# A changed opening of an attention-and-experts kernel: loads in one queue, normalisation factors in a group of four and a group of seven, rows scaled by GpSimd

## The chip, the cores and the metric

The kernel runs on one core of one Trainium2 chip. Its five engines run side by side, each through its own list of instructions in order, and wait for each other only through semaphores. TensorE (PE) multiplies and transposes, VectorE (DVE), ScalarE (ACT) and GpSimd (POOL) work element by element, and SyncE (SP) issues most of the transfers. The metric is the device time of one execution in microseconds (us). Before the change it was 407.39 us, the median of three executions (407.34 to 408.42).

## What is computed

The input is x with 1354 rows of 256 numbers, and a 1354 x 1354 matrix adj. First comes one attention layer over the normalised rows, then a layer of 8 experts of which each row uses its best two:

```python
xn = layernorm(x)
q, k, v = xn @ Wq.T + bq, xn @ Wk.T + bk, xn @ Wv.T + bv
x = x + softmax(q @ k.T / 16 + adj + adj) @ v
xn2 = layernorm(x)
probs = softmax(xn2 @ router_w + router_b)        # the two largest are kept as gates
h = xn2 @ w1[e] + b1[e]
y[e] = (silu(h @ wg[e] + bg[e]) * (h @ wv[e] + bv[e])) @ w2[e] + b2[e]
x = x + sum over the two chosen e of gate[e] * y[e]
```

Everything is in 32-bit floating point. A layernorm row needs its mean and one over the root of its variance; these two numbers are called the factors of a row below.

## The kernel before

The 1354 rows are 11 tiles of 128 rows (the last has 74). To keep the precision on TensorE, an operand is split into a high part (`_hi`, a rounded copy, written by ScalarE) and a low part (`_lo`, the remainder, written by VectorE or GpSimd), and a product is three matmuls: high by low, low by high, high by high. `product` (L1007) is that helper; nearly all matmuls carry its line, L1010.

The part that the change touches is the opening, some 43 of 407 us. It runs so:

- Loads. SP issues x in three groups of 4, 4 and 3 tiles (L431, L434), then b1, and waits for the weights Wk and Wq (`wqk_in`, L437) before it issues the expert matrices. ScalarE issues Wv, the two bias rows, Wk and Wq (L792 to L796).
- Weights on TensorE. Wv is turned (L1020), the biases are turned (L1025), and Wq and Wk are multiplied into one matrix `wqk` (L1031, which waits for both loads).
- Factors. VectorE takes the statistics of tiles 0 to 7 (`statistics`, L1403 and L1407), makes a rough inverse root (`rough_factors`, L1412 and L1414) and refines it in 14 steps (`finish_factors`, L374 to L379), all 8 tiles at once. The factors of tiles 8 to 10 come later; VectorE does their statistics and rough root, GpSimd the 14 steps.
- Rows. ScalarE scales tiles 0 and 1 (L801), GpSimd tiles 2 to 10 (L633), into `xn2_all`.
- The tile loop. For each tile t TensorE turns tile t+2 (`transpose_x`, L1055), then multiplies tile t with Wv (`value_rows`, L1092; six matmuls of 258 columns). ScalarE and VectorE split the turned tile (`x_hi` L807, `x_rest` L1426) and keep the value rows (`v_part` L812, `v_rows` L1419 and L1421). After tile 2 the first expert matrix w1 is turned (`turn_w1`, L1064), after tiles 3, 7 and 10 come the queries of a group of tiles (`queries`, two halves of six matmuls of 512 columns). `wqk_lo` (L1485) is the low half of `wqk`; the second half of `turn_w1` waits for it, since it writes over the bank from which `wqk_lo` is read.
- After tile 3 ScalarE has a burst in its list: the copy of a whole expert matrix (`matrix_hi(0)`, the 128x2048 form of L742), the two query copies (`keep_q`, L820), and `q_part` (the copy qs_hi). The next `x_hi` stands behind it.

Behind the opening come 11 attention tiles with the preparation of the experts' matrices beside them, and then the experts, 29 blocks of rows. All lists are written out in order by hand; no scheduler moves anything.

Of the kernel before, what the change touches and what calls it, by code (L numbers as in the profile page):

```python
# [47 lines left out]
def attention_then_top2_experts(  # L48
# [33 lines left out]
    FIRST = 2  # L82

    FACTORS = [(0, 2 * PER), (2 * PER, TILES - 2 * PER)]
# [9 lines left out]
    with ExitStack() as ctx:  # L94
# [87 lines left out]
        bk_turned = keep.place("bk_turned", [P, KD, 2])  # L182
# [106 lines left out]
        x_in = [sem(f"x_in{g}") for g in range(len(GROUPS))]  # L289
# [6 lines left out]
        rough1, newton1, factors_done = sem("rough1"), sem("newton1"), sem("factors_done")  # L296
# [65 lines left out]
        def finish_factors(wait_ge, engine, g, queue):  # L362

            mean, _, var, y, tmp, shift = factors_of(g)
            count = 14 * g

            def step(ins):
                nonlocal count
                count += 1
                ins.then_inc(newton1, 1)  # L370
                wait_ge(newton1, count)
            wait_ge(rough1, 2 * g + 2)
            for _ in range(3):
                step(engine.tensor_tensor(tmp, y, y, ALU.mult))  # L374
                step(engine.tensor_tensor(tmp, tmp, var, ALU.mult))
                step(engine.tensor_scalar(tmp, tmp, -0.5, 1.5, ALU.mult, ALU.add))
                step(engine.tensor_tensor(y, tmp, y, ALU.mult))
            step(engine.tensor_tensor(tmp, mean, y, ALU.mult))
            step(engine.tensor_scalar(shift, tmp, -1.0, None, ALU.mult))  # L379
            queue.sem_inc(factors_done)  # L380
# [11 lines left out]
        def _(sp):  # L392
# [36 lines left out]
            for g, (t0, n) in enumerate(GROUPS):  # L429
                whole = n if t0 + n < TILES else n - 1  # L430
                sp.dma_start(x1[:, t0:t0 + whole, :],  # L431
                             x[t0 * P:(t0 + whole) * P, :].rearrange("(t p) d -> p t d", p=P)
                             ).then_inc(x_in[g], 16)
# [3 lines left out]
            sp.wait_ge(wqk_in, 32)  # L437
# [119 lines left out]
        def _(pool):  # L557
# [35 lines left out]
            def add_bv(t):  # L593

                w = width(t)
                if t < FIRST:
                    pool.wait_ge(xn_done, t + 1)
                else:
                    pool.wait_ge(xn_last_done, t - FIRST + 1)
# [31 lines left out]
            def x_rows(t):  # L631
                w = width(t)
                G.tensor_scalar(xn2_all[:w, t, :], x1[:w, t, :], rs[:w, 1, t:t + 1], rs[:w, 3, t:t + 1],  # L633
                                ALU.mult, ALU.add).then_inc(xn_last_done, 1)
# [1228 lines left out]
```

## Time and profile before

| | |
|---|---|
| median of three executions | 407.39 us |
| the profiled execution's own time | 409.27 us |
| its span, first to last instruction | 407.5 us |
| TensorE busy | 382.1 us (94%) |
| VectorE busy | 301.9 us (74%) |
| GpSimd busy | 271.6 us (67%) |
| ScalarE busy | 177.5 us (44%) |
| granted TensorE clock, mean | 0.984 |

The profile is of one execution. The span leaves out 1.8 us that lie before the first and after the last instruction. A row of the timeline gives the start, the length and the engine of an instruction, then its line, what it writes and what it reads; a bracket at its end tells how long the engine had been idle and whose work ended the wait. SPq and ACTq are transfers being issued. PEclk is the granted share of TensorE's full clock of 2.4 GHz, so 0.50 is 1.2 GHz.

### The profile page before, as it was taken

How to read it: one execution, taken by the hardware profiler on the slowest of the kernel's cores; microseconds unless marked ns; L12 is line 12 of the kernel's file. 1: busy time of each engine (PE TensorE's matmuls, PEld its weight loads, DVE VectorE, ACT ScalarE, POOL GpSimd, SP SyncE). 2: the span in 40 equal slices, each digit the busy share in tenths (PEclk: the TensorE clock that was granted, in tenths of full speed). 3: DMA queues.
4: the chain of work that ended last, by engine and by line, in shares of the span. 5: the costliest groups of instructions: out<-in, count | busy, mean ns of one | idle time of the engine just before them, and what ended most of it. 6: DMA issues, size and time to landing. Idle time of an engine off the chain costs nothing.

```text
span 407.5 us, 7941 instructions
## 1 busy us (share of the span) xinstructions
PE 382.1 (94%) x2273; PEld 330.8 (81%) x2273; DVE 301.9 (74%) x730; ACT 177.5 (44%) x312; POOL 271.6 (67%) x308
## 2 busy tenths in 40 slices
PE   1999989989999999999999999999999999999990
PEld 0788879868898998988988877788888888888890
DVE  4777867978596896886988688777758576667663
ACT  1375494526535545455265446553222223333320
POOL 4643867993665966858659771699997750677770
PEclk9999999989999999999999999999999999999996
DMA  6880659758598697697685996887874722322255
GB/s 215 271 295 35 208 161 385 251 184 274 170 325 242 206 325 239 234 303 229 244 273 176 388 368 217 285 273 264 264 285 136 282 93 67 93 90 66 65 157 163
DMA packets 54006, 89.65 MB, mean 220 GB/s; under 512 B 4130, under 2 KB 34274, under 8 KB 52940
## 3 DMA queue, kind: packets, MB, share of 16 engines
q1 hardware_dynamic: 43432, 75.64, 55.7%
q10 hardware_dynamic: 8420, 7.72, 6.0%
q0 software_dynamic: 2112, 5.77, 4.7%
q8 instruction: 21, 0.34, 0.3%
q14 instruction: 21, 0.17, 0.1%
HBM read 56.24 MB, written 32.88 MB: 219 GB/s over the span
## 4 chain that ended last, share of the span: by engine, by line
PE 81%; DVE 9%; issue 4%; POOL 2%; DMA 1%; ACT 1%; ACTq 0%; DVEq 0%; POOLq 0%
PE ps L1320 30%; PE ps L1010 29%; PE ps L1214 6%; PE ps L1363 3%; PE ps L1216 3%; PE ps L1162 3%; DVE acc L1444 2%; PE ps L1295 2%; PE ps L1064 1%; DMA bias_rows<-in_L_gnn_bq 1%; PE ps L1172 1%; DVE probs L1601 1%; PE ps L1070 1%; PE ps L1071 1%; POOL expert_rows L627 1%
## 5 line engine op out<-in xcount | busy, mean ns | idle before, releaser
L603 POOL TENSOR_TENSOR lo<-raw,hi 128x512 fp32r<-128x512 f32 x60 | 78.3, 1336 | 54.9 <-DVE acc L1444 50.4
L1320 PE MATMUL ps<-weights,bT_hi 128*128 (+1 forms) x232 | 72.5, 393 | 0.0
L1010 PE MATMUL ps<-hi,w1T_lo 128*128 128x512 f32 x128 | 52.9, 413 | 1.1 <-DVE w1T_lo L1385 1.0
L1010 PE MATMUL ps<-hi,w1T_hi 128*128 128x512 f32 x128 | 50.9, 398 | 0.0
L1010 PE MATMUL ps<-lo,w1T_hi 128*128 128x512 f32 x128 | 50.6, 395 | 0.0
L1320 PE MATMUL ps<-weights,bT_lo 128*128 (+1 forms) x116 | 48.5, 418 | 1.5 <-issue 1.5
L1320 PEld LDWEIGHTS ps<-weights,bT_hi 128*128 128x128 f32 x232 | 43.7, 189 | 7.5
L1214 PE MATMUL ps<-v,pT_hi 128*128 128x256 f32 (+3 forms) x242 | 44.9, 287 | 0.7 <-DVE pT_lo L1385 0.7
L1444 DVE SCALAR_TENSOR_TENSOR acc<-raw,b1T,acc 128x512 f32<-128x512 f32 x48 | 42.0, 874 | 1.5
L1320 PE MATMUL ps<-weights,gT_hi 128*128 (+1 forms) x232 | 42.6, 281 | 0.0
L742 ACT ACTIVATE bT_hi<-ps 128x256 fp32r<-128x256 f32 x29 | 11.1, 383 | 69.7 <-PE ps L1295 43.9
L731 POOL DMA_INDIRECT picked<-expert_out,ypos_i x22 | 21.5, 975 | 25.0 <-DMA expert_out<-ysum 21.8
L742 ACT ACTIVATE ring<-ps 128x512 f32<-128x512 f32 x28 | 16.7, 596 | 48.2 <-PE ps L1010 44.8
L1214 PEld LDWEIGHTS ps<-v,pT_hi 128*128 128x128 f32 (+3 forms) x242 | 36.9, 187 | 0.9 <-DVE pT_lo L1385 0.9
L1803 DVE TENSOR_TENSOR ps<-ps,bias 128x512 f32<-128x512 f32 x29 | 20.3, 700 | 22.2 <-PE ps L1320 19.2
L1320 PEld LDWEIGHTS ps<-weights,gT_hi 128*128 128x128 f32 x232 | 35.7, 189 | 0.0
L1320 PE MATMUL ps<-weights,gT_lo 128*128 (+1 forms) x116 | 35.0, 302 | 0.1
L1216 PE MATMUL ps<-v,pT_lo 128*128 128x256 f32 (+3 forms) x121 | 34.2, 283 | 0.0
L1385 DVE TENSOR_TENSOR pT_lo<-ps,pT_hi 128x512 fp32r<-128x512 f32 (+5 forms) x44 | 20.3, 502 | 16.8 <-ACT pT_hi L742 16.8
L688 POOL TENSOR_TENSOR weights<-landed,weights 128x2048 fp32r<-128x2048 f32 x7 | 32.3, 4615 | 0.4
L742 ACT ACTIVATE hi<-raw 128x2048 fp32r<-128x2048 f32 x16 | 30.4, 1899 | 0.0
L1010 PEld LDWEIGHTS ps<-hi,w1T_lo 128*128 128x128 f32 x128 | 24.5, 191 | 6.0 <-DVE w1T_lo L1385 1.3
(227 smaller groups left out, 961.5 us busy)
## 6 DMA issues: line engine op xcount, KB each, us to landing
expert_rows<-zeros SPq DMA_DIRECT2D x11, 1024.0 KB, 10.5
raw<-in_L_ffn_wg SPq DMA_DIRECT2D x8, 1024.0 KB, 6.7
raw<-in_L_ffn_wv SPq DMA_DIRECT2D x8, 1024.0 KB, 7.3
products<-ring SPq DMA_DIRECT2D x28, 256.0 KB, 6.3
landed<-products SPq DMA_DIRECT2D x7, 1024.0 KB, 8.0
adj_sb<-in_adj SPq DMA_DIRECT2D x10, 677.0 KB
bias<-biases SPq DMA_DIRECT2D x8, 640.0 KB, 5.7
w1raw<-in_L_ffn_w SPq DMA_DIRECT2D x8, 512.0 KB, 5.5
```

The costliest lines, as they stand in the source:

```text
L603: G.tensor_tensor(lo[j % RAWS][:, k, :], raw[j % RAWS][:, k, :], r32(hi[j % HIS][:, k, :]), ALU.subtract).then_inc(m_lo, 1)
L688: G.tensor_tensor(weights[:, e % SLOTS, AT_LO:AT_LO + C_SIZE], landed[:, e % SLOTS, AT_LO:AT_LO + C_SIZE], r32(weights[:, e % SLOTS, AT_HI ...
L731: pool.indirect_dma_start(out=picked[:, t, k, :], out_offset=None, in_=ys, in_offset=bass.IndirectOffsetOnAxis(ap=ypos_i[:, t, k:k + 1], a ...
L742: return nc.scalar.activation(o, i, ACT.Copy)
L1010: last = nc.tensor.matmul(o, a, b, start=begins and n == 0, stop=ends and n == len(m) - 1)
L1162: last = nc.tensor.transpose(ps[:w, 3 + c % 2, (k - k0) * P:(k - k0) * P + n], probs[:n, k * P:k * P + w], ident[:n, :n])
L1214: nc.tensor.matmul(ps[:n, MIX, 0:D], pT[0][:w, k, :n], v[:w, k, i, :], start=k == 0 and i == 1, stop=False)
L1216: last = nc.tensor.matmul(ps[:n, MIX, 0:D], pT[1][:w, k, :n], v[:w, k, 0, :], start=False, stop=k == TILES - 1)
L1320: last = nc.tensor.matmul(o, stationary[i][:, k, :], part(e, ats[j] + k * width, width), start=n == 0, stop=n == len(m) - 1)
L1385: return V.tensor_tensor(o, a, b, ALU.subtract)
L1444: V.scalar_tensor_tensor(acc[j % ACCS][:, :], buf[:, k, :], b1T[:, e * KH + k:e * KH + k + 1], first_row[:, :] if k == 0 else acc[j % ACCS ...
L1803: V.tensor_tensor(ps[:, BANK_G[s % 2], :], ps[:, BANK_G[s % 2], :], bias_part(e_gu, 0), ALU.add).then_inc(g_sum, 1)
```

## The change

Loads. All first loads now go through SP in the order x tiles 0 and 1, x tiles 2 and 3, Wv, Wk, Wq, x tiles 4 to 7, x tiles 8 to 10, b1. SP no longer waits for the weights before it goes on to the expert matrices. ScalarE issues the two bias rows alone.

The rows below are the head of SP's list before the change (x_49 is x, raw the experts' matrices):

```order
L431 DMA x_49<-in_x 128x4x256 x2
L431 DMA x_49<-in_x 128x2x256
L434 DMA x_49<-in_x 74x256
L435 DMA b1rows<-in_L_ffn_b 32x128
L405 DMA w1raw<-in_L_ffn_w 128x2x512 [waits wqk_in]
L410 DMA raw_113<-in_L_ffn_wg 128x4x512
```

and these after it:

```order
L418 DMA x_49<-in_x 128x2x256 x2
L424 DMA wv_raw<-in_L_gnn_Wv 128x2x256
L425 DMA wk_raw<-in_L_gnn_Wk 128x2x256
L426 DMA wq_raw<-in_L_gnn_Wq 128x2x256
L418 DMA x_49<-in_x 128x4x256
L418 DMA x_49<-in_x 128x2x256
L429 DMA x_49<-in_x 74x256
L430 DMA b1rows<-in_L_ffn_b 32x128
L391 DMA w1raw<-in_L_ffn_w 128x2x512
L396 DMA raw_112<-in_L_ffn_wg 128x4x512
```

The three weights moved in front of tiles 4 to 10, and the wait for them is gone.

Factors. The first group is tiles 0 to 3 and the second tiles 4 to 10. For the first group VectorE has 10 refining steps in place of 14 (half of the variance is negated beforehand, and two operations are one); for the second GpSimd has 12. The statistics of tiles 8 to 10, all seven aggregates and the rough root of the second group now stand inside the tile loop, behind the value rows of tile 0. `wqk_lo` moved from ahead of the loop to behind the value rows of tile 1.

The rows below are VectorE's list before the change, from the low halves of the first two turned tiles on:

```order
L1385 TENSOR_TENSOR xT_lo<-ps,xT_hi 128x2x128 [waits xT_hi] x2
L1480 COPY bqk_sum<-ps 128x1 [waits small_mm]
L1481 TENSOR_SCALAR bq_turned<-ps 128x2
L1385 TENSOR_TENSOR wqk_lo<-ps,wqk_hi 128x512 [waits wqk_hi,cleared,small_done]
L1385 TENSOR_TENSOR xT_lo<-ps,xT_hi 128x2x128 [waits xT_hi]
L1419 TENSOR_SCALAR row_add<-ps,bqk_sum 128x1 [waits v_hi]
L1385 TENSOR_TENSOR v<-ps,v 128x256
```

and these the list after it, from the value rows of tile 0 (the first two rows) to `wqk_lo`:

```order
L1445 TENSOR_SCALAR row_add<-ps,bqk_sum 128x1 [waits v_hi]
L1396 TENSOR_TENSOR v<-ps,v 128x256
L1415 BN_STATS stats<-x_49 128x6 [waits x_in3]
L1415 BN_STATS stats<-x_49 128x6
L1415 BN_STATS stats<-x_49 74x6
L1422 BN_AGGR mv<-stats 128x2 [waits stat_done,mv_done]
L1422 BN_AGGR mv<-stats 128x2 [waits stat_done] x5
L1422 BN_AGGR mv<-stats 74x2 [waits stat_done]
L1425 TENSOR_SCALAR rs<-mv 128x7 [waits mv_done]
L1427 TENSOR_SCALAR rs<-rs 128x7 [waits rough1]
L1396 TENSOR_TENSOR xT_lo<-ps,xT_hi 128x2x128 [waits xT_hi]
L1445 TENSOR_SCALAR row_add<-ps,bqk_sum 128x1 [waits v_hi]
```

Behind the last of these rows stand the value rows of tile 1 and then `wqk_lo`, which was the fourth row before.

TensorE. The biases are turned before Wv. Tiles 4 and 5 are turned only between the two halves of the first queries, no longer after the value rows of tiles 1 and 2. Both halves of `turn_w1` now wait for `wqk_lo`. The rows below are the list before, from the last matmul of the value rows of tile 2 (w1raw is the expert matrix that is turned):

```order
L1010 MATMUL ps<-wvT_hi,xT_hi 128x258
L1064 MATMUL ps<-ident,w1raw 128x128 [waits w1_in]
L1064 MATMUL ps<-ident,w1raw 128x128 x3
L1064 MATMUL ps<-ident,w1raw 128x128 [waits wqk_lo]
L1064 MATMUL ps<-ident,w1raw 128x128 x3
L1055 MATMUL ps<-ident,xn_all 128x128 [waits xT_lo,xn_last_done]
L1055 MATMUL ps<-ident,xn_all 128x128
L1010 MATMUL ps<-wvT_hi,xT_lo 128x258 [waits v_lo,xT_lo]
```

and these the same place after:

```order
L1020 MATMUL ps<-wvT_hi,xT_hi 128x258
L1072 MATMUL ps<-ident,w1raw 128x128 [waits w1_in,wqk_lo]
L1072 MATMUL ps<-ident,w1raw 128x128 x7
L1020 MATMUL ps<-wvT_hi,xT_lo 128x258 [waits v_lo,xT_lo]
L1020 MATMUL ps<-wvT_lo,xT_hi 128x258
```

The wait for `wqk_lo` moved up by four matmuls, and the turning of tile 5 left this place.

Rows. GpSimd scales tiles 0, 2 and 3 and later 4 to 10, by subtracting the mean and multiplying; ScalarE scales tile 1 alone. GpSimd also takes over the small product `bqk_each`, which the bias matmuls on TensorE wait for, and ScalarE the two copies of the turned biases. The core of the diff:

```diff
-    FACTORS = [(0, 2 * PER), (2 * PER, TILES - 2 * PER)]
+    LOADS = [(0, PER // 2), (PER // 2, PER - PER // 2)] + GROUPS[1:]
+    FACTORS = [(0, PER), (PER, TILES - PER)]
...
+            load_x(0)
+            load_x(1)
+            sp.dma_start(wv_raw[:, :, :], Wv.rearrange("(k p) d -> p k d", p=P)).then_inc(wv_in, 16)
+            sp.dma_start(wk_raw[:, :, 0:D], Wk.rearrange("(k p) d -> p k d", p=P)).then_inc(wqk_in, 16)
+            sp.dma_start(wq_raw[:, :, :], Wq.rearrange("(k p) d -> p k d", p=P)).then_inc(wqk_in, 16)
+            load_x(2)
+            load_x(3)
...
-            sp.wait_ge(wqk_in, 32)
...
+                G.tensor_scalar(xn2_all[:w, t, :], x1[:w, t, :], mv[:w, t, 0:1], rs[:w, 1, t:t + 1],
+                                ALU.subtract, ALU.mult).then_inc(xn_last_done, 1)
...
+                for _ in range(3):
+                    step(G.tensor_tensor(tmp, y, half, ALU.mult))
+                    step(G.tensor_tensor(tmp, tmp, y, ALU.mult))
+                    step(G.tensor_scalar(tmp, tmp, 1.5, None, ALU.add))
+                    step(G.tensor_tensor(y, tmp, y, ALU.mult))
...
             pool.wait_ge(consts, 15)
-            pool.wait_ge(factors_done, 1)
-            for t in range(FIRST, 2 * PER):
+            pool.wait_ge(cleared, 7)
+            G.tensor_tensor(bqk_each[:, :], bqk[:, 0, :], wk_raw[:, :, D], ALU.mult).then_inc(bqk_mult, 1)
+            pool.wait_ge(newton1, ROWS_SCALED)
+            for t in (0, *range(2, PER)):
                 x_rows(t)
...
+            group_rows(1)
...
             for t in range(TILES):
-                if t + 2 < TILES:
+                if t + 2 < PER or PER <= t < TILES - 2:
                     x_hi(t + 2)
                 v_part(t)
+                if t == 0:
+                    act.wait_ge(wvT_lo, 3)
+                    copy(wqk[0][:, :, :], ps[:, 4:7:2, 0:D]).then_inc(wqk_hi, 1)
+                if t == PER - 1:
+                    x_hi(PER)
+                    x_hi(PER + 1)
...
                 if t == 2:
+                    pe.wait_ge(wqk_lo, 1)
                     turn_w1(0, 0, 5)
-                    pe.wait_ge(wqk_lo, 1)
                     turn_w1(0, 1, 4)
                 if t == 3:
-                    queries(0)
+                    queries(0, range(1))
+                    transpose_x(PER)
+                    transpose_x(PER + 1)
+                    queries(0, range(1, KD))
...
+                for i in range(3):
+                    V.tensor_tensor(tmp, y, half, ALU.mult).then_inc(newton1, 1)
+                    dve.wait_ge(newton1, 3 * i + 1)
+                    V.tensor_tensor(tmp, tmp, y, ALU.mult).then_inc(newton1, 1)
+                    dve.wait_ge(newton1, 3 * i + 2)
+                    V.scalar_tensor_tensor(y, tmp, 1.5, y, ALU.add, ALU.mult).then_inc(newton1, 1)
+                    dve.wait_ge(newton1, 3 * i + 3)
+                V.scalar_tensor_tensor(shift, y, -1.0, mean, ALU.mult, ALU.mult).then_inc(newton1, 1)
...
             for t in range(TILES):
-                if t + 2 < TILES:
+                if t + 2 < PER or PER <= t < TILES - 2:
                     x_rest(t + 2)
                 v_rows(t)
+                if t == 0:
+                    statistics(3)
+                    rough_factors(1)
+                if t == 1:
+                    dve.wait_ge(wqk_hi, 1)
+                    sub(wqk[1][:, :, :], ps[:, 4:7:2, 0:D], r32(wqk[0][:, :, :])).then_inc(wqk_lo, 1)
+                if t == PER - 1:
+                    x_rest(PER)
+                    x_rest(PER + 1)
```

## Rows read from the trace of the kernel before

**Rows 1.** The page: the chain that ended last, by engine.
```profile
PE 81%; DVE 9%; issue 4%; POOL 2%; DMA 1%; ACT 1%; ACTq 0%; DVEq 0%; POOLq 0%
```

**Rows 2.** Chain of waits in the opening: start us, length us, what.
```profile
9.15 0.18 DVE rs L1412
...
12.21 0.19 DVE rs L379
...
37.17 4.97 PE ps L1010 x30
```

**Rows 3.** Timeline, TensorE's first work and SP's issues of x.
```profile
0.80 1.55 SPq L431 DMA_DIRECT2D x<-in_x  x3
...
10.38 3.81 PE L1031 MATMUL ps<-wk_raw,wq_raw 128*128 128x258 f32 x8 [3.19 <-DMA wq_raw<-in_L_gnn_Wq]
...
15.55 0.61 PE L1039 MATMUL ps<-bqk_each,ones_f 128*128 128x1 f32 x4 [0.51 <-DVE bqk_each L1473]
...
17.18 0.36 PE L1010 MATMUL ps<-wvT_hi,xT_lo 128*128 128x258 f32 x1
```

**Rows 4.** Transfers: name, queue, KB, us to landing; stretches: busy times, PEclk, DMA share, GB/s.
```profile
wv_raw<-in_L_gnn_Wv ACTq DMA_DIRECT2D x1, 256.0 KB, 4.2
...
2.00:6.00 4.00, 0.86 (x4) 0.71 (x4) 0.68 (x3) 1.28 (x1) 2.92 (x15) 1.00 0.92 319
...
10.00:10.50 0.50, 0.12 (x1) 0.12 (x1) 0.43 (x3) 0.00 (x0) 0.00 (x0) 1.00 0.01 2
```

**Rows 5.** Timeline, VectorE and GpSimd between 13 and 22 us.
```profile
13.14 1.06 DVE L1403 BATCH_NORM_STATS2 stats<-x 128x6 f32<-128x256 f32 x3
...
14.12 0.29 DVE L1407 BATCH_NORM_AGGREGATE mv<-stats 128x2 f32<-128x6 f32 x3
...
14.86 0.50 DVE L1390 TENSOR_SCALAR rs<-rs 128x3 int32<-128x3 int32 x1
...
15.84 0.19 POOL L374 TENSOR_TENSOR rs<-rs 128x3 f32<-128x3 f32 x1
...
17.30 0.69 DVE L1385 TENSOR_TENSOR wqk_lo<-ps,wqk_hi 128x512 fp32r<-128x512 f32 x1
...
18.75 0.41 DVE L1385 TENSOR_TENSOR v<-ps,v 128x256 fp32r<-128x256 f32 x1
...
19.90 1.63 POOL L633 TENSOR_SCALAR xn_all<-x,rs 128x256 f32<-128x256 f32 x3 [0.21 <-POOLq L380]
```

**Rows 6.** Timeline, TensorE and ScalarE from the turning of w1 to tile 8.
```profile
5.14 1.08 PE L1020 MATMUL ps<-ident,wv_raw 128*128 128x128 f32 x4 [5.14 <-POOL up_to L590]
...
21.39 1.41 PE L1064 MATMUL ps<-ident,w1raw 128*128 128x128 f32 x8
...
23.58 0.39 PE L1010 MATMUL ps<-xT_hi,wqk_lo 128*128 128x512 f32 x1
23.81 0.39 PE L1010 MATMUL ps<-xT_lo,wqk_hi 128*128 128x512 f32 x1
...
24.06 1.91 ACT L742 ACTIVATE hi<-raw 128x2048 fp32r<-128x2048 f32 x1
...
27.62 0.37 ACT L742 ACTIVATE xT_hi<-ps 128x256 fp32r<-128x256 f32 x1
...
28.59 0.41 PE L1055 MATMUL ps<-ident,xn_all 128*128 128x128 f32 x2 [0.17 <-DVE xT_lo L1385]
...
50.73 1.04 PE L1064 MATMUL ps<-ident,w1raw 128*128 128x128 f32 x8
```

**Rows 7.** Stretches: busy us and count on PE, PEld, DVE, ACT, POOL; PEclk; DMA share; GB/s.
```profile
18.70:22.10 3.40, 3.40 (x18) 3.40 (x18) 1.92 (x8) 1.54 (x4) 2.37 (x7) 0.50 1.02 403
...
28.60:42.00 13.40, 13.27 (x73) 11.04 (x74) 9.91 (x23) 6.70 (x13) 5.16 (x5) 1.00 0.30 110
83.60:87.00 3.40, 1.90 (x13) 1.62 (x13) 3.33 (x8) 2.00 (x3) 3.36 (x3) 1.00 0.23 28
87.00:90.40 3.40, 3.40 (x10) 2.62 (x8) 1.99 (x6) 0.56 (x2) 3.40 (x4) 0.50 0.86 324
```

More of the change, by code:

```diff
@@ L287, in attention_then_top2_experts @@
         ys = nc.dram_tensor("expert_out", [BLOCKS * P, D], F32, kind="Internal").ap()
-        x_in = [sem(f"x_in{g}") for g in range(len(GROUPS))]
+        x_in = [sem(f"x_in{i}") for i in range(len(LOADS))]
         wv_in, wqk_in, bq_in = sem("wv_in"), sem("wqk_in"), sem("bq_in")
@@ L360, in factors_of, with rows_ready @@
             return [mv[:, t0:t0 + n, 0], mv[:, t0:t0 + n, 1]] + [rs[:, i, t0:t0 + n] for i in range(4)]
[L362 to L380, printed above, removed]
+        ROWS_SCALED = 9
+        def rows_ready(wait_ge, t):
+            if t == 1:
+                wait_ge(xn_done, 1)
+            else:
+                wait_ge(xn_last_done, max(t, 1))
         def store_result(engine, t0, t1):
@@ L595, in add_bv @@
                 w = width(t)
[L596 to L599, printed above, removed]
+                rows_ready(pool.wait_ge, t)
                 G.tensor_tensor(x1[:w, t, :], x1[:w, t, :], bv_row[:w, :], ALU.add).then_inc(bv_added, 1)
@@ L632, in x_rows, with group_rows, step @@
                 w = width(t)
[L633 to L634 removed]
+                G.tensor_scalar(xn2_all[:w, t, :], x1[:w, t, :], mv[:w, t, 0:1], rs[:w, 1, t:t + 1],
+                                ALU.subtract, ALU.mult).then_inc(xn_last_done, 1)
+            def group_rows(g):
+                _, _, half, y, tmp, _ = factors_of(g)
+                count = ROWS_SCALED + 1
+                def step(ins):
+                    nonlocal count
+                    count += 1
+                    ins.then_inc(newton1, 1)
+                    pool.wait_ge(newton1, count)
+                pool.wait_ge(rough1, 2 * g + 2)
+                for _ in range(3):
[3 more added lines that the diff above has]
+                    step(G.tensor_tensor(y, tmp, y, ALU.mult))
+                t0, n = FACTORS[g]
+                for t in range(t0, t0 + n):
+                    x_rows(t)
             pool.wait_ge(consts, 15)
[L637 to L638 removed]
+            pool.wait_ge(cleared, 7)
+            G.tensor_tensor(bqk_each[:, :], bqk[:, 0, :], wk_raw[:, :, D], ALU.mult).then_inc(bqk_mult, 1)
+            pool.wait_ge(newton1, ROWS_SCALED)
+            for t in (0, *range(2, PER)):
                 x_rows(t)
[L640 to L643 removed]
+            group_rows(1)
             pool.wait_ge(m_hi, 1)
@@ L825, in _ @@
             load_first_row(0)
-            for t in range(FIRST):
-                x_rows(t)
-            act.wait_ge(small_done, 1)
-            copy(wvT[0][:, :, D:VW], bk_turned[:, :, :]).then_inc(wvT_hi, 1)
-            act.wait_ge(wqk_mm, 1)
-            copy(wqk[0][:, :, :], ps[:, 4:7:2, 0:D]).then_inc(wqk_hi, 1)
+            x_rows(1)
             x_hi(0)
@@ L1094, in value_rows, with queries @@
                          for k in range(KD)]).then_inc(v_mm, 1)
-            def queries(g):
+            def queries(g, parts=range(KD)):
                 t0, n = GROUPS[g]
                 cols = slice(t0 * P, min(N, (t0 + n) * P))
-                for m in range(KD):
+                for m in parts:
                     if g > 0:
@@ L1397, in _, with statistics, rough_factors @@
             V.memset(wk_raw[:, :, D + 1], 0.0).then_inc(cleared, 1)
-            def statistics(g):
-                t0, n = GROUPS[g]
-                dve.wait_ge(x_in[g], 16 if t0 + n < TILES else 32)
+            def statistics(i):
+                t0, n = LOADS[i]
+                dve.wait_ge(x_in[i], 16 if t0 + n < TILES else 32)
                 for t in range(t0, t0 + n):
                     V.bn_stats(stats[:width(t), t, :], x1[:width(t), t, :]).then_inc(stat_done, 1)
+            def rough_factors(g):
+                t0, n = FACTORS[g]
                 dve.wait_ge(mv_done, t0 + 1)
```

76 lines of the change are left out of this document (33 added, 43 removed).

## The prediction

> **What bounds the kernel now.** I read the chain of waits first, then the opening's timeline engine by engine, then the stretches with their clock. The chain gives TensorE 81% [rows 1], so a microsecond of TensorE's waiting in the opening is a microsecond of the kernel if nothing later swallows it. Nothing does: from 28.6 to 42.0 TensorE is busy 13.27 of 13.40 us [rows 7], the chain runs through its matmuls there [rows 2], and each later stage waits for results of that one. So I look for the last place in the opening where TensorE waits for something else. It is at 28.59: the turning of tile 8 waits for the low half of tile 6, whose high half ScalarE copies only at 27.62, because its burst (whole matrix, two query copies, qs_hi) began at 24.06 [rows 6]. From the start of the burst to TensorE at 28.59 are 4.53 us that the change doesn't touch. **What the change is worth is how much earlier that burst starts**, and the burst starts when everything ahead of it in ScalarE's list is done.
>
> **The change, step by step.** All times are of the profiled execution.
>
> Loads. Ahead of Wq's last byte now stand five loads of 262,144 B, 1.31 MB. From 2.0 to 6.0 us the engines moved 319 GB/s, 1.28 MB, and the rest takes 0.1 more: 6.1. In the old trace 2 GB/s is all that moved after 10.0, and the product of the weights starts at 10.38 [rows 3, 4], so I add 0.35 for the signal and get 6.5. The bounds: 6.1 without that delay, and 7.1 if the fifth issue (0.80 and four times 0.52, from three issues in 1.55) takes as long as Wv's load, 4.2 us [rows 3, 4]. So Wq gains 3.9 us, between 3.3 and 4.3.
>
> First factors. The same rate gives tiles 0 to 3 at 2.0 + 1.65 + 0.35 = 4.0 us. Two statistics (0.35 each, from three in 1.06) and four aggregates (0.10 each) [rows 5] bring 5.1; two rough and ten refining steps at 0.206 (16 steps from 9.15 to 12.44, where the last of the old group ends with its signal) [rows 2] add 2.5: 7.6. GpSimd's first row takes 0.54 [rows 5], so tile 0 is ready at about 8.4. TensorE is in the product of the weights until 6.5 + 3.81 = 10.3 [rows 3]. All of the shorter refining and the move of tile 0 to GpSimd is therefore hidden behind that product, with 1.9 us to spare; without that cover it would cost the same 0.54 that a row takes. The bias rows, ScalarE's two small copies and GpSimd's `bqk_each` lie ahead of the product too. That removes the 0.51 us that TensorE waited at 15.55 [rows 3].
>
> Value rows of tile 0. They started 6.80 us after the product; without the 0.51 it is 6.3. So 6.5 + 6.3 = 12.8 against 17.18 [rows 3]: 4.4 us early.
>
> The new wait. VectorE had the remainder of value row 0 done at 18.75 + 0.41, 1.98 us after TensorE began that row [rows 3, 5]; now 14.8. Then comes what was moved there: three statistics 1.06, seven aggregates 0.68, two rough steps. Those took 0.18 each in one place and 0.50 in the other [rows 2, 5]; I take 0.5 for both, with 0.4 and 1.0 as ends. That is 2.2 us: 17.0. Behind them stand the low half of tile 3 (0.41, as a row of v), the value rows of tile 1 (0.2 and 0.41) and `wqk_lo` (0.69): 18.7. TensorE in the meantime has 18 matmuls of 258 columns (0.117 each, from 0.23 for 512 columns [rows 6]), one pair of transposes and b1 (0.4): it is done at 15.3 and then waits 3.4 us for `wqk_lo`, at the turning of w1. Queued behind that wait are the value rows of tile 3 and the queries, and ScalarE's burst waits for them. Before, the turning of w1 started at 21.39; 2.7 of the 4.4 us are left.
>
> To the burst. Eight transposes 1.04 [rows 6], six value matmuls 0.70, six query matmuls 1.40, four transposes 0.52, and 0.4 to the end of ScalarE's second copy: 18.7 + 4.1 = 22.8 against 24.06. Before, only transposes of one tile and value rows lay between; now half the queries and tile 4 do as well. That leaves 1.25 us, if TensorE runs at its full clock from 18.7 on.
>
> GpSimd's part is covered: the rough root is there at 17.0, twelve steps at 0.275 (fourteen between 15.84 and 19.69) and one row make 20.8 [rows 5], and TensorE wants tile 4 only at 21.9. If each step took 0.1 more, the cover would be gone. Tiles 4 to 7 are 1.84 MB into the queue, 8.1 us by the same rate, and tiles 8 to 10 end with the last byte, 10.4 as before; they are wanted at 8.6 and 14.8. The unblocked loads of the experts' matrices cost and bring nothing: w1 is wanted at 18.7 and the first matrix at 22.8, and they stand in the queue behind everything urgent.
>
> The clock. From 18.7 to 22.1 the old trace shows 0.50, 1.2 GHz, with TensorE busy throughout [rows 7]; half of 3.4 us, 1.7, is what such a stretch costs when it lies on work, and nothing when it lies on a wait. The other place where it fell, 87.0, comes after a stretch in which TensorE was busy only 1.90 of 3.40 us [rows 7]. In the new opening the wait of 3.4 us invites it. Part will lie on the wait itself, part on the work behind. Between 0 and 1.7 I take 0.65, a little under half, since the wait is as long as the stretch. The Trainium skill says in "TensorE: Matmul & The Clock Gate", section "HAM oscillation — how this bites in real kernels", that waits between bursts drop TensorE to half rate and that the drop is paid again at every such wait. The trace agrees at 87.0; by that rule every wait that the change adds would bring its own stretch, and the time would be that of the slower rival below, where by a clock that stays up it would be 407.39 - 1.25 = 406.1.
>
> **The sum.** 1.25 - 0.65 = 0.6 us gained: 409.27 becomes 408.7, and in terms of the median, 407.39, it is 406.8. What is late next is the burst itself: TensorE finishes the value rows of tile 5 at 22.4 + 1.40 + 0.52 + 1.40 = 25.7 and then waits for tile 6 until 22.8 + 4.53 = 27.3 or a little later, where before it waited 0.17 us. So of 4.4 us won by the loads, the new wait at `wqk_lo` and ScalarE's burst give back all but 0.6.
>
> **Rivals.**
>
> *Slower: two lower-clock stretches on work.* The waits at 15.3 and at 25.7 each leave TensorE about half idle for a while, as before 87.0 [rows 7]. If the lower level then lies wholly on the work up to the burst, and again on the gap-free work from 28 us on, that is 1.25 - 1.7 - 1.7 = 2.15 us lost: 409.5. It decides from the point where both lie on work; one alone gives 0.45 lost, which can't be told from no change. For it: both waits are as bad as the one that preceded 87.0. Against it: 26.4 to 42 had no such stretch before, and a part usually falls on idle time.
>
> *Faster: the product of the weights runs at the higher level.* In the old trace four transposes of Wv took 1.08 us, where eight take 1.04 at full clock and 1.41 at 0.50 [rows 6], though their clock column reads full, as all early rows do. So TensorE may be slow there without the column telling, and the product's 3.81 us with it. In the new order it follows Wv at once, not 4 us later, and could speed up within; that halves it, 1.9 us. VectorE then allows 1.8 of them (its statistics of tiles 4 to 7 end at about 10). 1.8 + 0.6 gives 405.0. Against it: the product itself is what would have to raise the level.
>
> *The loads don't come as ordered.* If one queue brings Wq only at 7.1, everything up to the burst is 0.6 later and the gain is gone: 407.4. For it: the old trace shows no stretch in which SP alone carried the opening. Against it: SP's issues are 0.52 us apart, closer than the 0.82 us that 262,144 B take at 319 GB/s.
>
> **How the numbers follow.** About 0.3%, 1.2 us, is what a measurement of this kernel can tell from no change. My forecast (406.8, its own range 405.8 to 407.8) has 0.45 and the late loads 0.10; both stay within that. The faster rival has 0.31 (below 406.2). The slower one has 0.14 (above 408.6). The range that I give, 404.9 to 408.9, takes in the faster rival's time and leaves out the ends of both. So faster 0.31, the same 0.55, slower 0.14.
>
> **What would show it.** In the new profile the product of the weights should start at 6.5 (6.1 to 7.1) and the value rows of tile 0 at about 12.8. The turning of w1 should show an idle time of some 3 us, ended by `wqk_lo`, at 18.7. ScalarE's 128x2048 copy should start near 23.4, and the turning of tile 8 should have waited 1.5 to 2 us at about 28. I am wrong if the product takes much less than 3.8 us, if the wait at `wqk_lo` is under 1.5 us, if GpSimd's row of tile 4 is what TensorE waits for, or if a stretch at 0.50 lies between 28 and 42.

## The result and the profile after

The changed kernel took **414.09 us** (median of 4 runs, 412.94 to 414.6) against 407.37 us for the kernel before in the same comparison: a ratio of **1.0164**, with a 95% interval from 1.0125 to 1.0204. It is about 6.7 us slower, and the forecast was 406.8 us. A second comparison later gave 1.0116 (1.0070 to 1.0162). Single runs of one kernel lie some microseconds apart, so the intervals are what to read. The two profiled executions lie only 3.7 us apart (spans of 407.5 and 411.2 us): that of before took 409.27 us, 1.9 more than its median. A difference read from the two traces is therefore not the difference of the medians.

The page of the changed kernel, parts 1 and 4: busy time of each engine with its share of the span of 411.2 us, and the chain that ended last, by engine [rows 1].

```profile
PE 383.0 (93%) x2273; PEld 331.5 (81%) x2273; DVE 304.3 (74%) x723; ACT 177.7 (43%) x312; POOL 279.8 (68%) x308
...
PE 79%; DVE 9%; issue 4%; ACT 2%; DMA 2%; POOL 2%; SPq 1%; DVEq 0%; ACTq 0%; POOLq 0%
```

One number stands out. GpSimd was busy 271.6 us on the page of before and is busy 279.8 us here, though it executes 308 instructions in both. So some of its instructions take longer. The chain of waits (start us, length us, what) says where TensorE pays [rows 2].

```profile
29.20 4.02 DVE acc L1470
33.23 0.35 DVE xT_lo L1396
33.58 0.14 issue
33.71 0.66 PE ps L1063 x2
34.37 8.66 PE ps L1020 x30
...
43.16 4.99 PE ps L1020 x30
...
260.70 2.85 PE ps L1331 x12
...
391.97 4.19 PE ps L1331 x24
```

The last row of [rows 2], the second thirty matmuls, stood at 37.17; its counterpart here stands at 43.16. **6.0 us are lost by then, in the first 43 us.** In these two executions the later stages give back 1.8 of it: the first expert's twelve matmuls began at 255.84 in the old chain and begin 4.9 later here, the last twenty-four began at 387.75 and begin 4.2 later. The first thirty took 6.53 us (from 30.50 on) and take 8.66. Ahead of them stands something that is not in the old chain at all: 4.02 us of one VectorE instruction, L1470, the bias gather (`acc = raw * b1T + acc`).

The timeline of the changed kernel shows it beside GpSimd and TensorE (start us, length us, engine, line, operation, shapes, count; in brackets the idle time just before and what ended it) [rows 3, 5, 6].

```profile
7.63 3.68 POOL L624 TENSOR_SCALAR xn_all<-x,mv,rs 128x256 f32<-128x256 f32 x3 [2.23 <-DVE rs L1438]
...
7.95 3.81 PE L1041 MATMUL ps<-wk_raw,wq_raw 128*128 128x258 f32 x8 [0.84 <-DMA wq_raw<-in_L_gnn_Wq]
...
13.66 0.37 PE L1020 MATMUL ps<-wvT_hi,xT_lo 128*128 128x258 f32 x1
...
18.94 1.97 PE L1072 MATMUL ps<-ident,w1raw 128*128 128x128 f32 x8 [2.19 <-DVE wqk_lo L1396]
...
21.21 9.02 POOL L624 TENSOR_SCALAR xn_all<-x,mv,rs 128x256 f32<-128x256 f32 x7
...
24.50 1.92 ACT L751 ACTIVATE hi<-raw 128x2048 fp32r<-128x2048 f32 x1
...
25.97 0.75 DVE L1470 SCALAR_TENSOR_TENSOR acc<-raw,b1T,acc 128x512 f32<-128x512 f32 x1
...
28.89 0.41 PE L1063 MATMUL ps<-ident,xn_all 128*128 128x128 f32 x2 [1.46 <-DVE xT_lo L1396]
...
29.12 4.11 DVE L1470 SCALAR_TENSOR_TENSOR acc<-raw,b1T,acc 128x512 f32<-128x512 f32 x1
...
30.20 2.48 POOL L594 TENSOR_TENSOR lo<-raw,hi 128x512 fp32r<-128x512 f32 x2
...
33.15 0.41 DVE L1396 TENSOR_TENSOR xT_lo<-ps,xT_hi 128x256 fp32r<-128x256 f32 x1
...
33.71 0.66 PE L1063 MATMUL ps<-ident,xn_all 128*128 128x128 f32 x2 [3.39 <-DVE xT_lo L1396]
```

The same three places in the kernel before, GpSimd's first two chunks, the third gather and the turning of tile 9:

```profile
26.05 2.89 POOL L603 TENSOR_TENSOR lo<-raw,hi 128x512 fp32r<-128x512 f32 x2 [4.52 <-ACT hi L742]
...
28.82 0.74 DVE L1444 SCALAR_TENSOR_TENSOR acc<-raw,b1T,acc 128x512 f32<-128x512 f32 x1
...
30.05 0.41 PE L1055 MATMUL ps<-ident,xn_all 128*128 128x128 f32 x2
```

Read the GpSimd rows first. Three rows (tiles 0, 2, 3) take 3.68 us, seven take 9.02: 1.22 to 1.23 us each, apart from one of 1.77 that runs beside a gather, where the old form took 1.63 for three [rows 5]. So GpSimd scales rows until 30.2 us. Its next work, two chunks of the remainder of matrix 0 (L594), has been ready by then and follows without a gap until 30.20 + 2.48 = 32.68; before, GpSimd stood idle for 4.52 us ahead of these chunks and was through with them at 28.94. Now VectorE: the gather at 25.97 takes 0.75 us, the same instruction at 29.12 takes 4.11 and ends at 33.23, 0.55 after GpSimd's gapless stretch. Behind it in VectorE's list is the low half of tile 7 (33.15), and for that TensorE waits 3.39 us at the turning of tile 9 (33.71).

Stretches of the same trace, columns as in [rows 7]:

```profile
2.00:6.00 4.00, 0.23 (x1) 0.18 (x2) 2.27 (x12) 1.21 (x3) 3.13 (x16) 1.00 0.93 283
6.00:8.00 2.00, 1.16 (x5) 0.76 (x5) 1.68 (x10) 0.83 (x2) 0.36 (x1) 1.00 0.92 277
...
18.90:22.30 3.40, 3.36 (x15) 3.36 (x16) 1.92 (x5) 1.26 (x3) 2.71 (x9) 0.50 0.28 47
29.10:32.50 3.40, 1.17 (x8) 0.79 (x6) 3.40 (x2) 0.78 (x3) 3.40 (x3) 1.00 0.19 69
32.50:39.30 6.80, 5.59 (x17) 4.71 (x18) 5.94 (x13) 3.66 (x5) 4.42 (x4) 0.50 0.00 0
```

In the stretch in which TensorE waited it was busy 1.17 of 3.40 us, and VectorE and GpSimd all of it. Then the granted clock is 0.50, the level of 1.2 GHz, for 6.8 us, of which the first 1.2 still lie on the wait and the rest on work without a gap. The 6.0 us therefore split as follows: TensorE reaches tile 8 0.3 later (28.89 against 28.59); from there to tile 9 it takes 4.82 and not 1.46, 3.4 more, which is the wait of 3.39; the first thirty matmuls cost 8.66 - 6.53 = 2.1 more, and the turning of tile 9, at the lower clock, 0.2.

### The profile page after: what moved, and what is told of

The parts are those of the page before. It is cut to its first block, busy times and chain, and to the rows that moved or that the text cites. A ratio compares the mean times of both kernels' runs of the same rounds, so it can differ in the third digit from the quotient of the medians.

```text
span 411.2 us, 7931 instructions
## 1 busy us (share of the span) xinstructions
PE 383.0 (93%) x2273; PEld 331.5 (81%) x2273; DVE 304.3 (74%) x723; ACT 177.7 (43%) x312; POOL 279.8 (68%) x308
## 4 chain that ended last, share of the span: by engine, by line
PE 79%; DVE 9%; issue 4%; ACT 2%; DMA 2%; POOL 2%; SPq 1%; DVEq 0%; ACTq 0%; POOLq 0%
PE ps L1331 30%; PE ps L1020 27%; PE ps L1225 6%; DVE acc L1470 3%; PE ps L1374 3%; PE ps L1227 3%; PE ps L1173 3%; PE ps L1072 2%; PE ps L1306 2%; DMA wq_raw<-in_L_gnn_Wq 1%; PE ps L1041 1%; PE ps L1183 1%; DVE probs L1628 1%; DMA xblk<-expert_rows 1%; POOL expert_rows L618 1%
## 5 line engine op out<-in xcount | busy, mean ns | idle before, releaser
L594 POOL TENSOR_TENSOR lo<-raw,hi 128x512 fp32r<-128x512 f32 x60 | 78.0, 1331 | 51.0 <-DVE acc L1470 51.0
L1470 DVE SCALAR_TENSOR_TENSOR acc<-raw,b1T,acc 128x512 f32<-128x512 f32 x48 | 45.3, 945 | 1.5
```

What stands on the lines that cost most here:

```text
L594: G.tensor_tensor(lo[j % RAWS][:, k, :], raw[j % RAWS][:, k, :], r32(hi[j % HIS][:, k, :]), ALU.subtract).then_inc(m_lo, 1)
L1470: V.scalar_tensor_tensor(acc[j % ACCS][:, :], buf[:, k, :], b1T[:, e * KH + k:e * KH + k + 1], first_row[:, :] if k == 0 else acc[j % ACCS ...
```

## The experiments

**Theory A.** The new row form (subtract, then multiply) takes 2.2 times as long on GpSimd. That keeps GpSimd busy until its chunks are ready and then run without a gap; VectorE's gather, which falls into this, waits for the end; TensorE waits behind the gather and then runs at the lower clock. **Rival B:** the new wait at `wqk_lo` and the order of the loads cost the time. **Rival C:** the seven rows come too late whatever each takes.

### Which form is slow

One kernel with nine rows in different forms; the differences to the kernel before, shortened (the rows of tiles 3 to 6, 8 and 9 then hold values that the model does not ask for):

```diff
+ 2: ((mv mean, rs factor), (subtract, mult)),   3: ((rs shift, rs factor), (subtract, mult)),
+ 4: ((rs shift, rs factor), (add, mult)),       5: ((rs factor, rs shift), (mult, subtract)),
+ 6: ((mv mean, rs factor), (mult, add)),        8: ((mv mean), (subtract)),
+ 9: ((rs factor), (mult)),          7 and 10: the old form, (mult, add)
```

> The kernel before, with GpSimd's rows in different forms, to read what each takes; rows other than those of tiles 7 and 10 hold values that the model does not ask for (tile 2 has the change's own form). Theory: subtract ahead of multiply is what is slow, 1.22 us for tile 2 (mean and factor) and tile 3 (both from the table of factors), while multiply-subtract (tile 5) and multiply-add with the mean's strided column (tile 6) take 0.55. Rival: the mean's strided column is what is slow: tiles 2, 6 and 8 take 1.22, tile 3 takes 0.55. Open before the run: add-multiply (tile 4), subtract alone (tile 8), multiply alone (tile 9).

Timeline of GpSimd in that kernel, tiles 2 to 7, then 8 and 9, in this order:

```profile
12.62 1.25 POOL L642 TENSOR_SCALAR xn_all<-x,mv,rs 128x256 f32<-128x256 f32 x1 [7.50 <-DVEq L380]
13.86 1.24 POOL L642 TENSOR_SCALAR xn_all<-x,rs 128x256 f32<-128x256 f32 x1
15.06 0.58 POOL L642 TENSOR_SCALAR xn_all<-x,rs 128x256 f32<-128x256 f32 x1
15.61 1.25 POOL L642 TENSOR_SCALAR xn_all<-x,rs 128x256 f32<-128x256 f32 x1
16.82 0.58 POOL L642 TENSOR_SCALAR xn_all<-x,mv,rs 128x256 f32<-128x256 f32 x1
17.36 0.58 POOL L642 TENSOR_SCALAR xn_all<-x,rs 128x256 f32<-128x256 f32 x1
...
21.99 0.92 POOL L642 TENSOR_SCALAR xn_all<-x,mv 128x256 f32<-128x256 f32 x1 [0.21 <-POOLq L380]
22.90 0.94 POOL L642 TENSOR_SCALAR xn_all<-x,rs 128x256 f32<-128x256 f32 x1
```

Every pair with a subtraction takes 1.24 to 1.25 us, whichever place the subtraction has and wherever the factors lie; every pair of add and multiply takes 0.58. The expectation missed at one point: multiply-subtract (tile 5) is slow as well. The strided mean is innocent (tile 6). The open points: add-multiply is fast, and one operation alone takes 0.92 to 0.94 whether it subtracts or multiplies, longer than the fast pair.

### The changed kernel with fast rows

Twice: with the old form and its two extra steps, and with add, then multiply, for which VectorE writes minus the mean.

```diff
- G.tensor_scalar(xn2_all[..], x1[..], mv[:w, t, 0:1], rs[:w, 1, t:t + 1], ALU.subtract, ALU.mult)
+ G.tensor_scalar(xn2_all[..], x1[..], rs[:w, 1, t:t + 1], rs[:w, 3, t:t + 1], ALU.mult, ALU.add)   # first
+ V.tensor_scalar(var, mean, -1.0, None, ALU.mult)                                                  # second
+ G.tensor_scalar(xn2_all[..], x1[..], mv[:w, t, 1:2], rs[:w, 1, t:t + 1], ALU.add, ALU.mult)       # second
```

> The changed kernel with one thing put back: GpSimd scales its rows in the old form (times a factor, plus a shift, both from the table of factors), so its group of seven has fourteen steps again and its first group waits for VectorE's tenth step. Theory A (the new row form, 1.22 to 1.26 us a row against 0.55, keeps GpSimd busy until 30.2 us, and its chunks then run without a gap against VectorE's bias gather): rows of 0.55, the last one done by 26 us, no gather over 2 us, TensorE's wait ahead of tile 9 falls from 3.39 to under 1, the stretch at the lower clock after 30 us goes with it, 406 to 408.5 us. Rival B (the new wait ahead of the turning of w1 and the loads' order cost the time): those stay as they are, 412 to 414 us. Rival C (the factors of the seven tiles come too late whatever the form): a gather of 3 us or more stays, 410 to 414 us.

> The changed kernel with GpSimd's rows as add, then multiply: VectorE writes minus the mean beside the mean (one operation of about 0.17 us a group), and the twelve steps stay twelve. Theory A: rows of 0.55 us, the last one done by 25.5 to 26 us, no gather over 2 us, TensorE's wait ahead of tile 9 under 1.5, 405.5 to 408 us; half a microsecond less than with the old form, whose group has two steps more, unless the chunks hide it. Rival (the seven rows come late whatever they take): 409 us or more.

Measured: ratio to the kernel before 0.9986 (0.9948 to 1.0024) and 1.0008 (0.9976 to 1.0040). The changed kernel itself, timed beside the second: 1.0116; by the medians of that comparison 412.15 against 408.05, so **the row form alone is worth about 4 us**. Timeline of the second, GpSimd, VectorE and TensorE:

```profile
20.18 4.64 POOL L624 TENSOR_SCALAR xn_all<-x,mv,rs 128x256 f32<-128x256 f32 x7
...
24.79 2.49 POOL L594 TENSOR_TENSOR lo<-raw,hi 128x512 fp32r<-128x512 f32 x2
...
26.48 0.41 PE L1064 MATMUL ps<-ident,xn_all 128*128 128x128 f32 x2 [1.40 <-DVE xT_lo L1397]
...
26.70 1.13 DVE L1472 SCALAR_TENSOR_TENSOR acc<-raw,b1T,acc 128x512 f32<-128x512 f32 x1
...
28.31 0.41 PE L1064 MATMUL ps<-ident,xn_all 128*128 128x128 f32 x2 [0.41 <-DVE xT_lo L1397]
```

Seven rows take 4.64 and not 9.02, GpSimd's pair of chunks ends at 27.28, the gather caught by it waits only 0.4 (again ending 0.55 behind the chunks), and tile 9 waits 0.41. The two extra steps of the old form don't show in the time. Rivals B and C in their plain form fall: the wait at `wqk_lo` is still there (2.26 us in this run) and the time is that of the kernel before. But no half microsecond is gained either.

### The kernel before with the slow rows

```diff
- G.tensor_scalar(xn2_all[..], x1[..], rs[:w, 1, t:t + 1], rs[:w, 3, t:t + 1], ALU.mult, ALU.add)
+ G.tensor_scalar(xn2_all[..], x1[..], mv[:w, t, 0:1], rs[:w, 1, t:t + 1], ALU.subtract, ALU.mult)
```

> The kernel before with one thing of the change: GpSimd scales its nine rows by subtract, then multiply. Theory A: six rows end at 20.0 us and not at 15.9, the last three at 27.6 and not at 21.5, no row is late for TensorE, but GpSimd's chunks begin at 27.6 and run without gaps against VectorE's gather of 28.8, which grows from 0.74 to 2 us or more; TensorE waits ahead of tile 9; 409 to 414 us. Rivals B and C (the form costs nothing by itself): 407.4 us within 0.5, as TensorE's waits are those of the kernel before.

Ratio 1.0012 (0.9970 to 1.0055): no cost that can be told from none, less than theory A gave. The timeline shows the same links, each shorter:

```profile
27.48 2.51 POOL L603 TENSOR_TENSOR lo<-raw,hi 128x512 fp32r<-128x512 f32 x2
...
28.20 2.34 DVE L1444 SCALAR_TENSOR_TENSOR acc<-raw,b1T,acc 128x512 f32<-128x512 f32 x1
...
31.03 0.41 PE L1055 MATMUL ps<-ident,xn_all 128*128 128x128 f32 x2 [1.63 <-DVE xT_lo L1385]
```

The chunks end at 29.99, the gather at 30.54, again 0.55 later. TensorE waits 1.63 and not 3.39. **So slow rows are not a price by themselves.** That the price is set by where the gather falls is what the next runs test.

### Taking the collision away, slow rows kept

First by time: GpSimd's first chunk waits for the third gather. Then by place: the third gather stands directly behind the second, ahead of the work for tiles 6 and 7.

```diff
-                 pool.wait_ge(acc_done, k + 1)
+                 pool.wait_ge(acc_done, max(k + 1, 3))          # first
-                 if t == 3: gather_bias(0, (0, 1))              # second
+                 if t == 3: gather_bias(0, (0, 1, 2))           # second; chunk 3 stays at t == 5
```

> The changed kernel with the slow rows kept; only the first chunk of GpSimd's remainder of matrix 0 waits for the third gather, as its third chunk does, and not for the first. Theory A, with the collision as the link between slow rows and TensorE: the third gather takes 0.75 to 1.8 us, not 4.11, TensorE's wait ahead of tile 9 falls from 3.39 to 1 or less, 407.5 to 410.5 us. Rival (the slow rows cost the time on another way, or the clock does): the gather is short and the time stays at 412 to 414.5.

> The changed kernel, slow rows and all, with one instruction moved: VectorE's third gather of matrix 0 stands directly behind the second (there VectorE had been idle from 26.7 to 28.3 us), and not behind the value rows of tile 4. Theory A, whose last link is that the long gather stands in VectorE's list ahead of what tile 9 waits for: no gather is caught between GpSimd's last row and its chunks, TensorE's wait ahead of tile 9 falls from 3.39 to 0.5 us or less, there is no half clock behind it, 405.5 to 408.5 us. Rival (slow rows cost on another way): 410 us or more.

The first: 1.0004 (0.9972 to 1.0035), tile 9 waits 0.19 us, the third gather takes 0.91. In the execution that was profiled the gather was done at 29.95 and GpSimd's last row at 30.07, so the new wait itself held nothing up there. It lets no chunk begin ahead of the end of the third gather, in any execution, and the ten times all lie between 406.6 and 410.8. The second: 1.0019 (0.9987 to 1.0051). Its timeline:

```profile
29.66 4.66 DVE L1470 SCALAR_TENSOR_TENSOR acc<-raw,b1T,acc 128x512 f32<-128x512 f32 x1
...
29.90 0.38 PE L1063 MATMUL ps<-ident,xn_all 128*128 128x128 f32 x2
...
30.00 3.77 POOL L594 TENSOR_TENSOR lo<-raw,hi 128x512 fp32r<-128x512 f32 x3
```

Here the expectation missed in an instructive way: a gather is caught all the same, the fourth, and for longer (4.66 us, behind three chunks, ending 0.55 after them). But tile 9 is already turned at 29.90 without waiting; the next wait of TensorE for VectorE is one of 0.51 at 38.12. The same collision, with nothing urgent queued behind it on VectorE, costs nothing that can be measured.

### The collision with fast rows

The candidate to beat both: add-multiply rows, `wqk_lo` ahead of the statistics of tiles 8 to 10, third gather early. With it go the two runs that make one of the moves each. The move of `wqk_lo`:

```diff
  if t == 0:
+     dve.wait_ge(wqk_hi, 1)
+     sub(wqk[1][:, :, :], ps[:, 4:7:2, 0:D], r32(wqk[0][:, :, :])).then_inc(wqk_lo, 1)
      statistics(3)
      rough_factors(1)
```

> As the run with add, then multiply; and VectorE forms the remainder of the product of weights (wqk_lo) ahead of the statistics of tiles 8 to 10, not behind them. Theory: TensorE's wait ahead of the turning of w1 falls from 2.2 to under 0.7 us and w1 is turned by 19; the factors of the seven tiles come 0.7 later, the row of tile 4 by 22.6, then TensorE waits for it or for tile 8 and 9, so that of the 1.5 to 2 us at most 1 is left at 42 us: 405 to 407.5 us. Rival: the whole of it is given back at tiles 8 and 9, and the time is that of the run with add, then multiply, within 0.3.

> The run with add, then multiply, with the same move of the third gather. Its TensorE waited 1.4 us ahead of tile 9 behind a gather of 1.13 us. Theory: that wait falls to 0.4 or less and the products behind it come about 1 us earlier, 405.5 to 407.2 us, which would be below the kernel before. Rival (the time is made up at a later wait): the same as the run with add, then multiply, 407 to 408.5 us.

> The candidate to beat both kernels: the changed one with add-then-multiply rows, the remainder of the product of weights ahead of the statistics of tiles 8 to 10, and the third gather directly behind the second. Theory (the three waits of TensorE that they shorten, 2.2 us at w1, 1.4 at tile 9 and the collision, lie on its chain one behind the other): no wait of over 1 us between 12 and 37 us, 404.5 to 406.5 us, below the kernel before. Rival (a wait removed there comes back at the next one, as in the two runs that shortened one each): 407 to 408.5 us, not told apart from the kernel before.

The single moves: 0.9997 (0.9962 to 1.0032) and 0.9991 (0.9952 to 1.0031), no gain that can be told. `wqk_lo` early removes the wait at w1, and TensorE waits 1.5 us for a value row's remainder and 1.1 for GpSimd's row instead: the rival. With the early gather alone TensorE no longer waits ahead of tile 9, and nothing is gained either. All three together: **1.0085 (1.0053 to 1.0116), slower**, outside both expectations. Its timeline and the stretch behind it:

```profile
25.35 4.36 DVE L1472 SCALAR_TENSOR_TENSOR acc<-raw,b1T,acc 128x512 f32<-128x512 f32 x2
...
26.68 2.48 POOL L594 TENSOR_TENSOR lo<-raw,hi 128x512 fp32r<-128x512 f32 x2
...
30.19 0.66 PE L1064 MATMUL ps<-ident,xn_all 128*128 128x128 f32 x2 [3.23 <-DVE xT_lo L1397]
...
29.30:36.10 6.80, 5.91 (x22) 5.29 (x23) 4.97 (x15) 3.63 (x6) 4.33 (x3) 0.50 0.01 2
```

The rows are fast here, and yet the third gather, the second of the two in the first row above, is caught between GpSimd's last row and its two chunks (it begins at 26.32, takes 3.39 and ends at 29.71, 0.55 after them), ahead of the low half that tile 8 needs; TensorE waits 3.23 us and the 6.8 us at half clock follow. It is the changed kernel's loss made by another cause, which is the best evidence for the links behind the rows, and a part of rival C is right: slow rows were the cause here, but they aren't the only way in.

### The clock's part

```diff
+ if t == 7:                                    # TensorE, ahead of the turning of tile 9
+     pe.wait_ge(w1T_lo, 2)
+     for _ in range(26):
+         nc.tensor.transpose(ps[:, 5, 0:P], ident[:, :], ident[:, :])
```

> The changed kernel with 26 more turnings of the unit matrix on TensorE, into a bank that nothing reads then, put ahead of the turning of tile 9, where TensorE waited 3.39 us: at 0.107 us each they fill 2.8 us of that wait and feed nothing. Theory (the loss has two parts: the wait, 3.2 us more than before, and the half clock that follows it for 6.8 us, which made the first thirty products of matrix 0 take 8.66 us and not 6.53): the gather still takes 4.1 us and tile 9 is as late, but the clock stays whole behind it and the thirty products take 6.5: 409.5 to 412 us. Rival (the lower clock comes whatever TensorE does there): a stretch at half clock between 30 and 40 us stays, 411.5 to 414.5 us.

> The changed kernel as it is, once more, beside the others of this call. In the run that was profiled the long gather began 0.11 us after one of GpSimd's rows had begun; gathers that began 0.18 us or more behind a row's start took 0.75 to 0.91 us there and in the run with the later chunks. Theory A (a gather that is caught so waits until GpSimd pauses): 412 to 415 us where it is caught, 407.5 to 410 in executions where the two start some tenths of a microsecond apart, so that the times may lie in two groups. Rival (a steady cost of the slow rows or of the order): all times 412 to 415.

With the filler the stretches that answer to the last two of the changed kernel read:

```profile
29.10:32.50 3.40, 3.40 (x31) 3.19 (x30) 3.40 (x1) 0.39 (x2) 3.02 (x3) 1.00 0.02 5
32.50:39.30 6.80, 6.14 (x31) 5.00 (x31) 5.87 (x14) 4.14 (x6) 4.29 (x3) 1.00 0.00 0
```

The gather takes 4.16 us, as without the filler (4.11), but TensorE is busy through the wait and the clock stays at 2.4 GHz; the thirty matmuls take 6.54. So in the trace the lower level follows the idle wait. In the times it is not settled: 1.0083 (1.0050 to 1.0116) against 1.0116 (1.0070 to 1.0162) for the changed kernel again, which overlap. The repeat showed the long gather once more (28.16 to 32.30, 4.14 us), a wait of 3.44 ahead of tile 9, 6.8 us at half clock from 31.2, and six times between 411.2 and 414.3: the loss is steady, and its two groups of times did not appear. One thing is different in the repeat: its clock is whole from 18 to 31 us, and TensorE waits for GpSimd's rows of tiles 4 and 5:

```profile
21.58 0.44 PE L1063 MATMUL ps<-ident,xn_all 128*128 128x128 f32 x2 [0.33 <-POOL xn_all L624]
...
22.79 0.44 PE L1063 MATMUL ps<-ident,xn_all 128*128 128x128 f32 x2 [0.77 <-POOL xn_all L624]
```

The runs with the filler and with the early gather show the same two waits. With the early gather the time is that of the kernel before all the same, so no loss that could be measured comes from them: this much of rival C happens, and is not the price.

### The loads put back

```diff
-             sp.dma_start(wv_raw[:, :, :], ...).then_inc(wv_in, 16)        # and wk_raw, wq_raw
+             sp.wait_ge(wqk_in, 32)                                        # ahead of load_w1(0)
+             act.dma_start(wv_raw[:, :, :], ...).then_inc(wv_in, 16)       # then bk, bq, wk_raw, wq_raw
```

> As the run with add, then multiply; but Wv, Wk and Wq are again issued by ScalarE's queue, and SyncE waits for Wk and Wq ahead of its later loads, as in the kernel before. Theory (the loads' order is worth what the head start of TensorE is): the product of weights starts at 9 to 10.4 us and not at 7.5 to 8, the value rows of tile 0 at 15 to 16, and by 42 us at most 1 us of it is left: 0 to 1 us above the run with add, then multiply. Rival (the whole head start counts): 2 us or more above. Rival (the loads are hidden either way): the same within 0.3.

Ratio 1.0061 (1.0030 to 1.0091) against 1.0008 for the same kernel with the new loads: by the medians of that comparison 410.20 - 408.05 = 2.15 us. The product of the weights starts at 9.37 and not at 7.53. **The new order of the loads, with the wait that it removes, is worth about 2 us**, more than the theory's 1 and as the first rival said; the two intervals still overlap a little, so the size is rough.

## Why the prediction was wrong, step by step

- *Loads.* The product was to start at 6.5 (6.1 to 7.1) and starts at 7.95, outside the bounds; in the other runs of this order at 7.44 to 8.61. Wq landed 5.08 us after its issue at 2.83, where the upper bound took the 4.2 of Wv. The step assumed that what is queued behind Wq doesn't run ahead of it, and 319 GB/s. The stretches show 283 GB/s from 2 to 6 us and 277 from 6 to 8: 1.13 MB, and up to 7.6 (7.95 less the 0.35 for the signal) another 0.44, together 1.57 MB, where 1.31 were counted up to Wq's last byte. So by this estimate some 0.26 MB of other traffic had moved by then, and at a lower rate. The rival with the late loads had the right sign.
- *First factors and value rows.* The covering held: GpSimd's first row ends at 8.9 and the product at 11.76. (The 7.6 and 0.54 of that step make 8.1 and not 8.4; nothing hangs on it.) The value rows start at 13.66, 5.7 after the product (forecast 6.3).
- *The wait at `wqk_lo`.* Right in kind and place: 18.94 against 18.7, and 2.19 us long against 3.4, since TensorE came later. The two rough steps were counted at 0.5 together and took 0.37 (17.13 to 17.50).
- *ScalarE's burst.* 24.50; the forecast was 22.8, or near 23.4 with the clock. The row of tile 4 was ready at 22.4 and not at 20.8.
- **The step that failed: "GpSimd's first row takes 0.54 [rows 5]", and with it "GpSimd's part is covered".** The 0.54 was read from a multiply-add, and the edit changes the operation to subtract-multiply: 1.22 to 1.23. Moreover only the first row of the seven was followed, to see whether tile 4 is in time; the other six, and what GpSimd does next, were not. They end at 30.2.
- **The second: that nothing behind 28.6 swallows or adds time, read from TensorE being busy 13.27 of 13.40 us there [rows 7].** The "4.53 us that the change doesn't touch" held (4.39, from 24.50 to 28.89), and the wait ahead of tile 8 came as forecast (1.46; "1.5 to 2 us at about 28"). But directly behind it stands VectorE's third gather, whose length depends on GpSimd: 0.74 became 4.11. The 3.39 us ahead of tile 9 were in no term and in no rival.
- *Clock.* One stretch at half clock was counted with 0.65 us. There were two: from 18.9 to 22.3, with TensorE busy 3.36 of 3.40, and 6.8 us from 32.5. The first lay wholly on work: from the turning of w1 to the burst it took 5.56 us and not 4.1, so the term was nearer 1.5 than 0.65, and the burst began 0.44 later than before. In the repeat there is no such stretch (its eight turnings take 1.09 us), and the burst begins at 23.55, 0.51 earlier than before, though TensorE waits there for GpSimd's row of tile 4, one of the signs that were named. The second stretch, from 32.5, is what the slower rival described ("again on the gap-free work from 28 us on"), and what was named as proof of an error. Its cause was another one, and its price together with the wait more than twice the rival's. The faster rival is out: the product took its 3.81 us, and 3.28 to 3.81 in the other runs of this order; half of 3.81 in none.
- *What was won* by the loads (about 2 us) is real. With the old loads the new order of the work is 1.0061 of the kernel before, so it costs what the loads win. That it does so at `wqk_lo` and at tiles 8 and 9 is read from the waits and not shown: without the wait at `wqk_lo` nothing was gained. With fast rows the whole change comes out at no difference, as the forecast said, but partly by luck: the head start was 2.4 us and not 3.9, the wait at `wqk_lo` 2.2 and not 3.4, the clock's term larger.

What stays open: with add-multiply rows the second thirty matmuls stood at 35.44 in the profiled execution, 1.73 earlier than in that of before, and yet the medians are equal. The execution of before that was profiled was a long one, which may be part of it. In that of the fast rows the last twenty-four expert matmuls began at 387.41, only 0.34 earlier; where the rest goes in the experts' stage was not tested.

## What to carry to other kernels

A duration belongs to an operation with its pair of ALU functions (add and multiply, or a pair with a subtraction), not to "a row on GpSimd": an edit that swaps the pair needs its own price, and where the trace has none the bounds have to include the double. When an engine off the critical path becomes slower, follow all its work to the next pause, not only its first result, and ask which instruction of another engine can be caught by it and what is queued behind that one. Here a gather caught for 4.66 us cost nothing that could be measured, and one caught for 3.4 to 4.2 us cost 3 to 7, by what stood behind it in VectorE's list.

## What the runs showed of the hardware

- GpSimd's 128x256 row with two per-partition factors: 0.55 to 0.58 us for multiply-add and add-multiply, 1.22 to 1.25 for any pair with a subtraction, 0.92 to 0.94 for one operation alone. Beside a VectorE gather single rows took longer: 0.98 to 1.00 for add-multiply, 1.77 for subtract-multiply.
- A VectorE gather (two inputs from SBUF, 0.74 us alone) that met GpSimd's chunks ended 0.55 us after the end of GpSimd's gapless stretch: 32.68 to 33.23 in the changed kernel, 29.99 to 30.54, 33.77 to 34.32 and 29.16 to 29.71 in three others. The Trainium skill says in "SBUF — State Buffer", section "SBUF: two separate sides", that a VectorE operation with two SBUF inputs and a GpSimd operation that reads SBUF exclude each other, and that the later one waits for the whole instruction. The trace agrees that the gather waits, with two differences. It waited through two and three GpSimd instructions, not one; only in the run with add-multiply rows and the early gather did it get its turn after the first chunk (ended 28.28, 0.55 after that chunk). And gathers that began 0.07 to 0.26 us into a slow row with another row behind it took only 0.83 to 1.02 and ended inside that row, while those that began 0.06 to 0.11 us into the last row, with the chunks behind it, took 4.11 to 4.16. What decides who comes next was not found.
- TensorE's clock fell to 1.2 GHz for 6.8 us at the end of each of the waits of 3.2 to 3.4 us at 30 us, and not behind the one that was filled with matmuls. In the kernel before with the slow rows 3.4 us at half clock (31.7 to 35.2, granted clock 0.51) followed a wait of 1.63. The wait of 2.2 to 2.3 us ahead of the turning of w1 was followed by such a stretch in four of the eight profiled executions that had it and not in the other four, the changed kernel and its repeat on different sides; so the length of a wait alone did not decide it.
